# A six-stage decoder: scales of the quantised feed-forward on GpSimd with its output product one turn later, and another order in the sparse attention's set-up

## The chip, the core and the metric

One program runs on one core of a Trainium2 chip. The metric is the device time of the whole program in microseconds; lower is better. Engines are called as in the profile: PE (TensorE matrix products; PEld its weight loads), DVE (VectorE), ACT (ScalarE), POOL (GpSimd), SP (SyncE, which issues most transfers).

## What is computed

A decoder on x of 4 x 1024 tokens with 256 features. Six sub-layers follow one another, each added to x and followed by a layer norm. The change touches the third and the fourth:

```python
# third: every activation is rounded to 8 bits by its row's largest value, every weight to -1, 0, 1
def _bitlinear(x, w): return einsum('bsi,oi->bso', _act_quant(x), _weight_quant(w))
x = _layernorm(x + _bitlinear(silu(_bitlinear(x, w_gate)) * _bitlinear(x, w_up), w_down))

# fourth: three kinds of attention, weighted by a softmax gate, for each of the 4 sequences
q, k = rope(x @ Wq), rope(x @ Wk); v = x @ Wv
...   # 64 compressed keys and values, each a weighted sum of 16 tokens plus a position term
...   # importance = (sum of q over tokens) . compressed keys, top 2 blocks, 16 selected keys
g = softmax(x @ Wg + bg)
out = (g0 * attention(compressed) + g1 * attention(selected) + g2 * attention(window of 64)) @ Wo + bo
```

In the third, `_act_quant` multiplies by 127 / max|x| of the row, rounds, and divides again; in the fourth the importance is one row of 64 numbers for all tokens of a sequence.

## The kernel before

x stays in SBUF as `all_x` (features on partitions, tokens along a row). Each stage has its own instruction streams for the five engines, written out by hand and tied by semaphores (`wait_ge`, `then_inc`). Each engine works strictly in the written order, and a wait holds everything behind it on that engine. No scheduler reorders anything.

**Quantised feed-forward** (`quantised_ffn`, tiles `ffn_...`). 32 tiles of 128 tokens go through a software pipeline; all engines run the same count of turns, `step(k, j)`, in which they work on different tiles. In turn k DVE makes the gated product of tile k (`gated`, L1229: two halves of 512), takes its row maximum (L1234) and two small scale operations (L1196, L1198), then `back_h` (L1240: the scale that undoes the rounding, times the weight's mean), the rounding of tile k-1 (`quant_h`, L1247), the rounding of x for tile k+3 (`quant_x`, L1218), the scales of x for tile k+4 (`scale_x`, L1204, L1196, L1198), their two products with the weights' means (`back_x`, L1211, two instructions of one column each), and the residual add of tile k-2 (`add`, L1253). PE does the output product of tile k-2 first (`down`, L1064), then turns of x (L1023, L1032), the gate and up products of tile k+1 (L1044), the turn of the output (L1072) and of h (L1054). ACT rounds x (L1106) and h (L1129), scales the output (L1144), copies turned tiles (L1112, L1136) and applies silu (L1121). POOL only copies x tiles (L1184). `gate_up` waits for `gated` of the tile before, `down` for ACT's copy L1136, `add` for the turn L1072.

**Sparse attention** (`sparse_attention`, tiles `nsa_...`). For each of 4 sequences a set-up runs, and then 32 slots of attention (8 token tiles times 4 groups of heads) in a second pipeline. The set-up on PE: q and k projections with their rope (L1443, L1451), v and the gate's logits (L1465, eight token tiles in two alternating banks), the importance row (L1472), the turn of k (L1480), the position of the selected blocks (L1484), the compressed and selected values (L1489, L1490), the selected keys (L1494). Then come the first scores (L1514). DVE does the rope, then for each of two feature halves the sum of q (L1768) and the compressed keys (L1771, L1774, L1776), then top-2 (L1787, L1790), the picks (L1798), masks, and gates (L1808). ACT copies x for v (L1614, L1616), splits k by head parity (L1622, eight of them), moves v (L1626, L1627), the turned k (L1632), gate exponentials (L1634), compressed values (L1637) and at last the key tiles (L1646) for which L1514 waits. POOL copies q, k, v and mask of each token tile (from L1724) once the split, v, masks and gates are there. Before the first scores PE also waits until DVE has the selected values (L1816).

Of the kernel before, what the change touches and what calls it, by code (L numbers as in the profile page):

```python
# [946 lines left out]
def quantised_ffn(nc, xf, io, eps):  # L947
# [30 lines left out]
             "added h_half").split()  # L978
    s = {n: st.sem(n) for n in names}
    FIRST, LAST = -4, N + 1  # L980
# [32 lines left out]
    with nc.Block() as block:  # L1013
        @block.tensor
        def _(pe):
# [59 lines left out]
            def step(k, j):  # L1075
                down(k - 2)
                turn_x(k + 4, j)
                turn_xq(k + 2)
                gate_up(k + 1, (j + 1) % X)
                turn_o(k - 2)  # L1080
                turn_hq(k - 1)

# [17 lines left out]
        def _(act):  # L1100
# [45 lines left out]
            def step(k, j):  # L1146
                round_x(k + 3, (j + 3) % X)
                round_h(k - 1, (j - 1) % X)
                scale_o(k - 2, (j - 2) % X)
                copy_xq(k + 2, (j + 2) % X)  # L1150
                silu(k + 1, (j + 1) % X)
                copy_hq(k - 1)
# [21 lines left out]
        def _(pool):  # L1174
# [10 lines left out]

            for n in range(X):
                copy_x(n, n)
            with pool.Fori(0, N // X - 1) as i:
                for j in range(X):
                    copy_x(X * i + X + j, j)  # L1190

        @block.vector
        def _(dve):
# [12 lines left out]

            def back_x(n, u):
                if tile(n):
                    return
                for k in range(2):  # L1210
                    dve.tensor_scalar(xm[:, u, 3 + k:4 + k], xm[:, u, 1:2], wmean[:, k:k + 1], None, ALU.mult).then_inc(s["xscaled"], 1)  # L1211
# [25 lines left out]
            def back_h(n, u):  # L1237
                if tile(n):
                    return
                dve.tensor_scalar(hm[:, u, 3:4], hm[:, u, 1:2], wmean[:, 2:3], None, ALU.mult).then_inc(s["hscaled"], 1)  # L1240

# [14 lines left out]
            def step(k, j):  # L1256
                gated(k, j)
                back_h(k, j)
                quant_h(k - 1)
                quant_x(k + 3)  # L1260
                scale_x(k + 4, j)
                back_x(k + 4, j)
                add(k - 2)
# [15 lines left out]
            back_x(0, 0)  # L1279
            quant_x(0)  # L1280
            scale_x(1, 1)
            back_x(1, 1)
# [3 lines left out]
            back_x(2, 2)  # L1286
# [3 lines left out]
            back_x(3, 3)  # L1290
# [6 lines left out]
def sparse_attention(nc, xf, io, eps):  # L1297
# [120 lines left out]
    with nc.Block() as block:  # L1418
# [7 lines left out]
        def _(pe_):  # L1426
# [4 lines left out]
            with pe_.Fori(0, B) as b:  # L1431
# [54 lines left out]
                pe_.wait_ge(s["v_moved"], ONE + (b + 1) * 2 * NQ)  # L1486
                pe_.wait_ge(s["sel_done"], ONE + b * NQ + NQ)
                for i in range(NQ):
                    pe_.matmul(S_[:, 2, 0:D], picks[:, i, :], v[:, i + 1, :, 0:DH], start=i == 0, stop=False)  # L1489
                pe_.matmul(S_[:, 2, 0:D], pe_w[:], pe[:], start=False, stop=True).then_inc(s["cv_mm"], 1)  # L1490
# [1447 lines left out]
```

## Time and profile before

| what | us |
|---|---|
| median of 3 runs | 4777.89 (4775.39 to 4782.72) |
| profiled execution, its own time | 4782.34 |
| its span | 4780.5 |
| PE busy | 3847.8 (80%) |
| DVE busy | 3213.6 (67%) |
| ACT busy | 2027.6 (42%) |
| POOL busy | 489.6 (10%) |

The stages do not overlap except for early loads, so a microsecond gained inside one stage is a microsecond of the whole. Busy shares of the whole span mix six stages with different limits; for each of the two stages the time line of its own engines has to be read. In a time line, the bracket at the end of a row is the idle time of that engine before the row, and what ended it; rows of the same line that follow each other are merged, with their count behind the x. Matrix products overlap one another, so from one row to the next the start times count, not the durations.

### The profile page before, as it was taken

What the parts mean: (1) busy time and instruction counts of PE and PEld (TensorE: products, weight loads), DVE (VectorE), ACT (ScalarE), POOL (GpSimd) and SP (SyncE); (2) the same over time, 40 slices, a digit from 0 to 9 for tenths busy, and PEclk for the clock granted to TensorE, in tenths of its full rate; (3) what the DMA queues carried; (4) which work ended last, traced back from release to release, by engine and by line L of the source; (5) the groups of instructions that cost most, each with busy time, mean ns of one, the idle gap of its engine ahead of it and who ended that gap; (6) DMA issues with size and microseconds to landing.
All of it is one profiled execution on the core that took longest, in us unless ns stands there. A gap on an engine that the chain in (4) does not pass through costs nothing. (4 is left out here: it accounts for less than half of the span.)

```text
span 4780.5 us, 64134 instructions
## 1 busy us (share of the span) xinstructions
PE 3847.8 (80%) x19294; PEld 2538.8 (53%) x19310; DVE 3213.6 (67%) x7451; ACT 2027.6 (42%) x4467; POOL 489.6 (10%) x631
## 2 busy tenths in 40 slices
PE   6566666666676647678989888899998999999999
PEld 3354444454454434344555555434444777777776
DVE  4999999999999983876767676634445333333333
ACT  5344444444444413874655555556553111111112
POOL 1111111111111111111000001101110000000000
PEclk7667666666667657998989999999999999999999
DMA  0000000000000002000000000000003000000001
GB/s 20 6 8 9 7 10 7 7 8 7 10 7 9 7 6 70 1 22 10 1 1 1 1 1 1 23 0 0 0 0 132 9 9 8 2 10 9 9 5 66
DMA packets 53046, 62.70 MB, mean 13 GB/s; under 512 B 6319, under 2 KB 34657, under 8 KB 52016
## 3 DMA queue, kind: packets, MB, share of 16 engines
q1 hardware_dynamic: 50672, 58.53, 3.6%
q0 software_dynamic: 1024, 0.28, 0.2%
q8 instruction: 110, 1.80, 0.2%
q14 instruction: 152, 1.25, 0.1%
q10 hardware_dynamic: 1088, 0.84, 0.1%
HBM read 42.83 MB, written 16.25 MB: 12 GB/s over the span
## 5 line engine op out<-in xcount | busy, mean ns | idle before, releaser
L2698 DVE TENSOR_TENSOR mesa_far_products<-mesa_far_products 128x128 f32<-128x128 f32 (+22 forms) x656 | 400.6, 611 | 3.3
L2690 DVE TENSOR_TENSOR mesa_far_products<-mesa_U 128x1760 f32<-128x1760 f32 (+3 forms) x224 | 402.1, 1795 | 0.0
L1831 DVE TENSOR_REDUCE nsa_top<-nsa_scores 128x4 f32<-128x256 f32 (+2 forms) x384 | 181.8, 529 | 151.3 <-PE nsa_scores L1518 133.7
L2139 PE MATMUL mesa_bank<-mesa_identity,mesa_k_beta 128*128 128x128 f32 x64 | 21.2, 434 | 282.0 <-ACT mesa_solution L2289 282.0
L2181 PE MATMUL mesa_bank<-mesa_v,mesa_weights 128*128 128x16 f32 x1024 | 184.6, 323 | 74.9 <-DVE mesa_weights L2627 57.0
L2181 PEld LDWEIGHTS mesa_bank<-mesa_v,mesa_weights 128*128 128x128 f32 x1024 | 182.4, 271 | 110.7 <-DVE mesa_weights L2627 84.4
L2130 PE MATMUL mesa_bank<-mesa_kk,all_x 128*128 128x136 f32 x1024 | 205.0, 360 | 41.6 <-issue 33.7
L2114 PE MATMUL mesa_bank<-mesa_log_f_upto,mesa_after 128*128 128x512 f32 x256 | 225.3, 978 | 6.1 <-ACT all_x L2341 5.2
L2341 ACT ACTIVATE all_x<-mesa_bank 128x512 f32<-128x512 f32 x128 | 76.0, 597 | 361.4 <-DVE mesa_weights L2627 333.4
L2130 PEld LDWEIGHTS mesa_bank<-mesa_kk,all_x 128*128 128x128 f32 x1024 | 185.8, 259 | 61.6 <-issue 59.2
L2198 PE MATMUL mesa_bank<-mesa_identity,mesa_o_normed 128*128 128x128 f32 x64 | 21.8, 444 | 227.2 <-POOL mesa_o_normed L2517 227.2
L509 ACT ACTIVATE ffn_hidden_b<-ffn_hidden_b,ffn_row_scales 128x256 f32<-128x256 f32 x128 | 65.0, 508 | 327.3 <-DVE ffn_hidden_b L567 327.3
L509 ACT ACTIVATE ffn_hidden_a<-ffn_hidden_a,ffn_row_scales 128x256 f32<-128x256 f32 x128 | 64.9, 507 | 323.1 <-DVE ffn_hidden_a L567 323.1
L1843 DVE TENSOR_TENSOR nsa_prob<-nsa_scores,nsa_top 128x384 f32<-128x384 f32 (+2 forms) x512 | 192.0, 434 | 4.4
L2351 ACT COPY mesa_A<-mesa_bank 128x272 f32<-128x272 f32 x256 | 162.3, 634 | 73.3 <-PE mesa_bank L2130 69.7
L770 PE MATMUL slot_bank<-slot_slots,slot_whhT 128*128 128x512 f32 x384 | 175.3, 592 | 0.0
L567 DVE TENSOR_TENSOR ffn_u<-ffn_u,ffn_bank 128x256 f32<-128x256 f32 x128 | 53.9, 421 | 164.8 <-PE ffn_bank L418 164.8
L2139 PEld LDWEIGHTS mesa_bank<-mesa_identity,mesa_k_beta 128*128 128x128 f32 x64 | 9.2, 202 | 288.6 <-issue 168.5
L1650 ACT ACTIVATE nsa_prob<-nsa_prob 128x1088 f32<-128x1088 f32 x128 | 142.2, 1111 | 40.8 <-DVE nsa_prob L1843 38.4
L2334 ACT ACTIVATE mesa_log_f_upto<-mesa_upto,mesa_log_f 128x128 f32<-128x128 f32 x512 | 153.1, 387 | 0.8
L1656 ACT COPY nsa_probT<-nsa_turned 128x512 f32<-128x512 f32 x256 | 138.3, 589 | 21.0 <-PE nsa_turned L1532 11.7
L1532 PE MATMUL nsa_turned<-nsa_identity,nsa_prob 128*128 128x128 f32 x1024 | 146.8, 289 | 0.0
(492 smaller groups left out, 9692.2 us busy)
## 6 DMA issues: line engine op xcount, KB each, us to landing
x_out<-all_x SPq DMA_DIRECT2D x16, 512.0 KB, 7.0
all_x<-x_out SPq DMA_DIRECT2D x15, 512.0 KB, 7.3
mesa_x_chunk<-in_x SPq DMA_DIRECT2D x32, 128.0 KB, 2.5
mesa_x_residual<-in_x SPq DMA_DIRECT2D x32, 128.0 KB, 2.5
x_out<-mesa_wo_out SPq DMA_DIRECT2D x32, 128.0 KB, 2.2
x_out<-ffn_x_tile SPq DMA_DIRECT2D x7, 512.0 KB, 3.1
ffn_h_w<-in_h1T SPq DMA_DIRECT2D x3, 1024.0 KB, 11.2
ffn_h_w<-in_h2T SPq DMA_DIRECT2D x3, 1024.0 KB, 15.9
```

The costliest lines, as they stand in the source:

```text
L770: mm = pe.matmul(bank[q][:], whhT[:, c, rows[g]], cur[:, c, x], start=c == 0, stop=stop and c == C - 1)
L1532: mm = pe_.transpose(T_[:, half, j * QT:(j + 1) * QT], prob[:, u, o:o + P], ident[:])
L1650: act.activation(prob[:, c % 2, :], prob[:, c % 2, :], ACT.Exp, scale=float(DH) ** -0.5).then_inc(s["exp_done"], 1)
L1831: dve.tensor_reduce(mx[:, u, r, :], S_[:, :, cols], AX.X, ALU.max).then_inc(s["max_done"], 1)
L1843: dve.tensor_tensor(dst[r][:, heads, :], S_[:, heads, cols], mx[:, u, r, heads].unsqueeze(2).to_broadcast([P, heads.stop - heads.start, co ...
L2114: pe.matmul(bk[d % 2][:], after[:], grouped(lfU[:], d), start=True, stop=False)
L2130: mm = pe.matmul(bk[2 + k % 2][:, e * TRI:(e + 1) * TRI], dec[:, u, q, d, j, :], kk[:, head(d, j), :], start=True, stop=True)
L2181: mm = pe.matmul(bk[7][:, h * DH:(h + 1) * DH], pm[:, d % 2, j * L:(j + 1) * L], vs[:, u, q, h * DH:(h + 1) * DH], start=d == 0 and j == 0 ...
L2334: act.activation(lfU[:, h, :], upto[:], ACT.Copy, scale=lf[:, u, q, h:h + 1]).then_inc(s["lfu_done"], 1)
L2351: act.copy(AY[:, u, 0:TRI, q * H + h0:q * H + h0 + 2].rearrange("p m e -> p e m"), src).then_inc(s["a_moved"], 1)
L2690: a = step(dve.tensor_tensor(far_p[:, 0:rows * size, :].rearrange("p (i j) s -> p i j s", i=rows), U[:, 0:rows, r:DH + 1, :], U[:, r, 0:ro ...
L2698: a = step(dve.tensor_tensor(far_p[:, 0:half * size, :], far_p[:, 0:half * size, :], far_p[:, (left - half) * size:left * size, :], ALU.add))
```

## The change

In the feed-forward, `back_x` and `back_h` leave DVE and become one POOL instruction each (`back_x` with two columns in one). POOL now runs the same turns as the other engines. On PE `down` of tile k-2 goes from the turn's first place to its last, and the output's turn, scaling and residual add are those of tile k-3; the pipeline has one more turn at its end. On ACT the copy L1136 of tile k-1 at the turn's end becomes that of tile k-2 in its middle. On DVE the add comes right behind `gated`, and `scale_x` ahead of `quant_x`.

In the attention's set-up, the two sums of q go from DVE to ACT (an activation with an accumulator, between the copies of the rope). ACT splits k after the turned k and the gate exponentials instead of ahead of v. PE makes the selected keys ahead of the compressed values, which now go into the bank `nsa_out`, and its wait for the selected values moves from ahead of the first scores to the third slot.

```diff
--- before.py
+++ after.py
@@ -1183,11 +1183,32 @@
+            def back_x(n, u):
+                if tile(n):
+                    return
+                pool.wait_ge(s["xstep"], ONE + 2 * n + 1)
+                pool.sem_inc(s["carrier"], 1)
+                pool.tensor_scalar(xm[:, u, 3:5], wmean[:, 0:2], xm[:, u, 1:2], None, ALU.mult).then_inc(s["xscaled"], 2)
+
+            def back_h(n, u):
+                if tile(n):
+                    return
+                pool.wait_ge(s["hstep"], ONE + 2 * n + 1)
+                pool.sem_inc(s["carrier"], 1)
+                pool.tensor_scalar(hm[:, u, 3:4], hm[:, u, 1:2], wmean[:, 2:3], None, ALU.mult).then_inc(s["hscaled"], 1)
+
+            def step(k, j):
+                if not tile(k + X):
+                    copy_x(k + X, j)
+                back_h(k - 1, (j - 1) % X)
+                back_x(k + 3, (j + 3) % X)
-            with pool.Fori(0, N // X - 1) as i:
-                for j in range(X):
-                    copy_x(X * i + X + j, j)
+            pool.wait_ge(s["wm_done"], ONE + 1)
+            for n in range(X - 1):
+                back_x(n, n)
+            steps(pool, step)
...
@@ -1255,12 +1265,10 @@
             def step(k, j):
                 gated(k, j)
-                back_h(k, j)
+                add(k - 3)
                 quant_h(k - 1)
+                scale_x(k + 4, j)
                 quant_x(k + 3)
-                scale_x(k + 4, j)
-                back_x(k + 4, j)
-                add(k - 2)
...
@@ -1073,12 +1073,12 @@
                 mm.then_inc(s["o_turned"], 1)
             def step(k, j):
-                down(k - 2)
                 turn_x(k + 4, j)
                 turn_xq(k + 2)
+                turn_o(k - 3)
                 gate_up(k + 1, (j + 1) % X)
-                turn_o(k - 2)
                 turn_hq(k - 1)
+                down(k - 2)
             pe.wait_ge(s["ident_here"], ONE + 16)
...
@@ -1145,11 +1145,11 @@
             def step(k, j):
                 round_x(k + 3, (j + 3) % X)
+                scale_o(k - 3, (j - 3) % X)
                 round_h(k - 1, (j - 1) % X)
-                scale_o(k - 2, (j - 2) % X)
+                copy_hq(k - 2)
                 copy_xq(k + 2, (j + 2) % X)
                 silu(k + 1, (j + 1) % X)
-                copy_hq(k - 1)
             def round_w(k):
...
@@ -1483,20 +1487,19 @@
                 pe_.wait_ge(s["posf"], ONE + b + 1)
                 pe_.matmul(S_[:, 1, 0:2], ones[:], pos0[:], start=True, stop=True).then_inc(s["pos_mm"], 1)
-                pe_.wait_ge(s["v_moved"], ONE + (b + 1) * 2 * NQ)
                 pe_.wait_ge(s["sel_done"], ONE + b * NQ + NQ)
-                for i in range(NQ):
-                    pe_.matmul(S_[:, 2, 0:D], picks[:, i, :], v[:, i + 1, :, 0:DH], start=i == 0, stop=False)
-                pe_.matmul(S_[:, 2, 0:D], pe_w[:], pe[:], start=False, stop=True).then_inc(s["cv_mm"], 1)
                 pe_.wait_ge(s["ktok_moved"], ONE + (b + 1) * NQ)
                 for c in range(C):
                     for i in range(NQ):
                         mm = pe_.matmul(T_[:, 2, c * SEL:(c + 1) * SEL], ktok[:, i, c * P:(c + 1) * P], picks[:, i, NB:NB + SEL],
                                         start=i == 0, stop=i == NQ - 1)
                 mm.then_inc(s["selk_mm"], 1)
+                pe_.wait_ge(s["v_moved"], ONE + (b + 1) * 2 * NQ)
+                pe_.wait_ge(s["x_added"], ONE + C * NQ * b)
+                for i in range(NQ):
+                    pe_.matmul(O_[:, 0:D], picks[:, i, :], v[:, i + 1, :, 0:DH], start=i == 0, stop=False)
+                pe_.matmul(O_[:, 0:D], pe_w[:], pe[:], start=False, stop=True).then_inc(s["cv_mm"], 1)
                 pe_.wait_ge(s["kc_split"], ONE + 8 * (b + 1))
-                pe_.wait_ge(s["vsel_done"], ONE + NG * (b + 1))
-                pe_.wait_ge(s["vcs_moved"], ONE + 2 * (b + 1))
                 pe_.wait_ge(s["mask_done"], ONE + b * NQ + NQ)
                 pe_.wait_ge(s["gate_done"], ONE + 3 * (b + 1))
...
@@ -1590,6 +1593,9 @@
                         turn_back(n, c - 3, wo_of, added)
                     elif wo_of is not None:
                         through_wo(wo_of)
+                    if p == 2:
+                        pe_.wait_ge(s["vsel_done"], ONE + NG * (b + 1))
+                        pe_.wait_ge(s["vcs_moved"], ONE + 2 * (b + 1))
                     if 2 <= p <= LAST + 2:
                         weigh(n, c - 2)
                     if 1 <= p <= LAST + 1:
...
@@ -1612,15 +1618,12 @@
                     if r == 1:
                         act.wait_ge(s["v_mm"], ONE + b * NQ)
                         act.copy(xb[:, 0, :], xf[:, 0, bass.ts(b, S)]).then_inc(s["x_copied"], 1)
+                    if r in (5, 6):
+                        act.wait_ge(s["roped"], ONE + b * 8 + 2 * (r - 4))
+                        act.wait_ge(s["qsum_done"], ONE + b * C + r - 5)
+                        act.activation(kw_prod[:], qT[:, r - 5, :], ACT.Copy, accum_out=qsum[:, r - 5:r - 4]).then_inc(s["qsum_done"], 1)
                     if r == 3:
                         act.copy(xb[:, 1, :], xf[:, 1, bass.ts(b, S)]).then_inc(s["x_copied"], 1)
-                for r in range(4):
-                    m, t = r // 2, r % 2
-                    x = slice(t * W, (t + 1) * W)
-                    act.wait_ge(s["roped"], ONE + b * 8 + 5 + r)
-                    for par in range(2):
-                        act.activation(keo[:, m, par, PAD + t * W:PAD + (t + 1) * W], kr[:, m, x], ACT.Copy,
-                                       scale=parity[:, par:par + 1]).then_inc(s["k_split"], 1)
                 for i in range(NQ):
                     act.wait_ge(s["v_mm"], ONE + b * NQ + i + 1)
                     act.copy(v[:, i + 1, :, 0:DH], S_[:, 2 + i % 2, 0:D].rearrange("p (h d) -> p h d", h=H)).then_inc(s["v_moved"], 1)
...
@@ -1632,9 +1635,13 @@
                     act.copy(ktok[:, i, :], T_[:, i % 2, 0:D]).then_inc(s["ktok_moved"], 1)
                 act.wait_ge(s["g_shift"], ONE + b + 1)
                 act.activation(ge[:], gl[:], ACT.Exp).then_inc(s["g_exp"], 1)
-                act.wait_ge(s["cv_mm"], ONE + b + 1)
-                for u in range(2):
-                    act.copy(vcp_t[0:NB, u, :, 0, 0:DH], S_[0:NB, 2, 0:D].rearrange("p (h d) -> p h d", h=H)).then_inc(s["vcs_moved"], 1)
+                for r in range(4):
+                    m, t = r // 2, r % 2
+                    x = slice(t * W, (t + 1) * W)
+                    act.wait_ge(s["roped"], ONE + b * 8 + 5 + r)
+                    for par in range(2):
+                        act.activation(keo[:, m, par, PAD + t * W:PAD + (t + 1) * W], kr[:, m, x], ACT.Copy,
+                                       scale=parity[:, par:par + 1]).then_inc(s["k_split"], 1)
                 act.wait_ge(s["selk_mm"], ONE + b + 1)
                 act.copy(kcomp[:, :, NB:CS], T_[:, 2, 0:C * SEL].rearrange("p (c m) -> p c m", c=C)).then_inc(s["selk_moved"], 1)
                 act.wait_ge(s["selk_moved"], ONE + b + 1)
...
@@ -1644,6 +1651,9 @@
                         dst = k_t[:, u].rearrange("p (c e) k -> p c e k", c=C)[:, :, par, :]
                         for at, part in ((slice(0, NB), slice(0, NB)), (slice(WIN, KEYS), slice(NB, CS))):
                             act.activation(dst[:, :, at], kcomp[:, :, part], ACT.Copy, scale=parity[:, par:par + 1]).then_inc(s["kc_split"], 1)
+                act.wait_ge(s["cv_mm"], ONE + b + 1)
+                for u in range(2):
+                    act.copy(vcp_t[0:NB, u, :, 0, 0:DH], O_[0:NB, 0:D].rearrange("p (h d) -> p h d", h=H)).then_inc(s["vcs_moved"], 1)
                 act.sem_inc(s["carrier"], 1)
                 def exps(n, c):
                     act.wait_ge(s["shifted"], LATE + SHIFTS * (n * NG + c + 1))
...
@@ -1765,8 +1775,7 @@
                 dve.wait_ge(s["imp_mm"], ONE + b)
                 dve.wait_ge(s["kc_split"], ONE + 8 * b)
                 for c in range(C):
-                    dve.tensor_reduce(qsum[:, c:c + 1], qT[:, c, :], AX.X, ALU.add).then_inc(s["qsum_done"], 1)
-
+                    dve.wait_ge(s["qsum_done"], ONE + b * C + C)
                     dve.wait_ge(s["kc_red"], ONE + b * C + c)
                     dve.tensor_tensor(kw_prod[:].rearrange("p (n k) -> p n k", k=16), kr[:, c, :].rearrange("p (n k) -> p n k", k=16),
                                       wkc[:].unsqueeze(1).to_broadcast([P, NB, 16]), ALU.mult).then_inc(s["kc_w"], 1)
...
@@ -1812,7 +1821,7 @@
                 dve.wait_ge(s["vcs_moved"], ONE + 2 * (b + 1))
                 for g in range(NG):
                     c, _, par = head(g, 0)
-                    src = S_[NB:P, 2, c * P:(c + 1) * P].rearrange("p (h e d) -> p h e d", h=G, e=2)[:, :, par, :]
+                    src = O_[NB:P, c * P:(c + 1) * P].rearrange("p (h e d) -> p h e d", h=G, e=2)[:, :, par, :]
                     dve.tensor_tensor(vsel[:, g, :, 0:DH], src, own_sel.unsqueeze(2).to_broadcast([G * SEL, G, DH]), ALU.mult) \
                         .then_inc(s["vsel_done"], 1)
                 dve.wait_ge(s["gate_done"], ONE + 3 * (b + 1))
```

The order that results on PE in the feed-forward, one turn of the unrolled start, before: `ffn_out` from `ffn_w_tern` is the output product, `ffn_xT` and `ffn_xqT_bank` are turned x, `ffn_out` from `ffn_identity` is the turned output, `ffn_hqT_bank` the turned h.

```order
L1064 MATMUL ffn_out<-ffn_w_tern,ffn_h_quantisedT 128x256 x8
L1023 MATMUL ffn_xT<-ffn_identity,ffn_x_tile 128x128 x2
L1032 MATMUL ffn_xqT_bank<-ffn_identity_b,ffn_x_quantised 128x128 x2
L1044 MATMUL ffn_gate<-ffn_w_tern,ffn_x_quantisedT 128x512 x4
L1044 MATMUL ffn_up<-ffn_w_tern,ffn_x_quantisedT 128x512 x4
L1072 MATMUL ffn_out<-ffn_identity,ffn_o 128x128 x2
L1054 MATMUL ffn_hqT_bank<-ffn_identity_b,ffn_h_quantised 128x128 x8
```

The same turn on PE after:

```order
L1023 MATMUL ffn_xT<-ffn_identity,ffn_x_tile 128x128 x2
L1032 MATMUL ffn_xqT_bank<-ffn_identity_b,ffn_x_quantised 128x128 x2
L1072 MATMUL ffn_out<-ffn_identity,ffn_o 128x128 x2
L1044 MATMUL ffn_gate<-ffn_w_tern,ffn_x_quantisedT 128x512 x4
L1044 MATMUL ffn_up<-ffn_w_tern,ffn_x_quantisedT 128x512 x4
L1054 MATMUL ffn_hqT_bank<-ffn_identity_b,ffn_h_quantised 128x128 x8
L1064 MATMUL ffn_out<-ffn_w_tern,ffn_h_quantisedT 128x256 x8
```

The output product stands last in the turn, and the output's turn ahead of gate and up.

DVE in one turn of the feed-forward, before:

```order
L1229 SCALAR_TENSOR_TENSOR ffn_h<-ffn_up,ffn_x_scales,ffn_silu 128x512 x2
L1234 TENSOR_REDUCE ffn_h_scales<-ffn_h 128x1
L1196 TENSOR_SCALAR ffn_h_scales<-ffn_h_scales 128x1
L1198 RECIPROCAL ffn_h_scales<-ffn_h_scales 128x1
L1240 TENSOR_SCALAR ffn_h_scales<-ffn_h_scales,ffn_w_mean 128x1
L1247 TENSOR_SCALAR ffn_h_quantised<-ffn_h_rounded 128x1024
L1218 TENSOR_SCALAR ffn_x_quantised<-ffn_x_rounded 128x256
L1204 TENSOR_REDUCE ffn_x_scales<-ffn_xT 128x1
L1196 TENSOR_SCALAR ffn_x_scales<-ffn_x_scales 128x1
L1198 RECIPROCAL ffn_x_scales<-ffn_x_scales 128x1
L1211 TENSOR_SCALAR ffn_x_scales<-ffn_x_scales,ffn_w_mean 128x1 x2
L1253 TENSOR_TENSOR all_x<-all_x,ffn_out 128x2x128
```

And after:

```order
L1244 SCALAR_TENSOR_TENSOR ffn_h<-ffn_up,ffn_x_scales,ffn_silu 128x512 x2
L1249 TENSOR_REDUCE ffn_h_scales<-ffn_h 128x1
L1217 TENSOR_SCALAR ffn_h_scales<-ffn_h_scales 128x1
L1219 RECIPROCAL ffn_h_scales<-ffn_h_scales 128x1
L1263 TENSOR_TENSOR all_x<-all_x,ffn_out 128x2x128
L1257 TENSOR_SCALAR ffn_h_quantised<-ffn_h_rounded 128x1024
L1225 TENSOR_REDUCE ffn_x_scales<-ffn_xT 128x1
L1217 TENSOR_SCALAR ffn_x_scales<-ffn_x_scales 128x1
L1219 RECIPROCAL ffn_x_scales<-ffn_x_scales 128x1
L1233 TENSOR_SCALAR ffn_x_quantised<-ffn_x_rounded 128x256
```

The three small products with `ffn_w_mean` (L1240, and L1211 twice) are gone from it; the rest is there, with the add further up.

PE in the attention's set-up, from the importance row on, before:

```order
L1472 MATMUL nsa_scores<-nsa_k_comp,nsa_q_sum 1x64 x2
L1480 MATMUL nsa_turned<-nsa_identity,nsa_kT 128x128 x16
L1483 REGISTER_ALU
L1484 MATMUL nsa_scores<-nsa_top_start,nsa_ones 128x2
L1486 ISA
L1489 MATMUL nsa_scores<-nsa_v,nsa_comp_and_selected 128x256 x8
L1490 MATMUL nsa_scores<-nsa_pe,nsa_pe_w 128x256
L1491 ISA
L1494 MATMUL nsa_turned<-nsa_comp_and_selected,nsa_k_token 128x16 x16
```

And after:

```order
L1476 MATMUL nsa_scores<-nsa_k_comp,nsa_q_sum 1x64 x2
L1484 MATMUL nsa_turned<-nsa_identity,nsa_kT 128x128 x16
L1487 REGISTER_ALU
L1488 MATMUL nsa_scores<-nsa_top_start,nsa_ones 128x2
L1491 ISA
L1494 MATMUL nsa_turned<-nsa_comp_and_selected,nsa_k_token 128x16 x16
L1497 ISA
L1498 ISA
L1500 MATMUL nsa_out<-nsa_v,nsa_comp_and_selected 128x256 x8
L1501 MATMUL nsa_out<-nsa_pe,nsa_pe_w 128x256
```

The selected keys (L1494 in both) have changed places with the compressed and selected values.

## Rows read from the trace of the kernel before

**Rows 1.** Feed-forward's loop: busy us of PE, PEld, DVE, ACT, POOL; granted clock; DMA.

```profile
1975.00:2110.00 135.00, 100.36 (x757) 65.07 (x769) 127.18 (x352) 112.98 (x179) 7.64 (x19) 1.00 0.00 0
```

**Rows 2.** Time line of DVE, one turn: start us, us, row [idle before].

```profile
2044.96 1.41 DVE L1229 SCALAR_TENSOR_TENSOR ffn_h<-ffn_up,ffn_x_scales,ffn_silu 128x512 f32<-128x512 f32 x2
...
2047.99 0.19 DVE L1240 TENSOR_SCALAR ffn_h_scales<-ffn_h_scales,ffn_w_mean 128x1 f32<-128x1 f32 x1
2048.10 0.68 DVE L1247 TENSOR_SCALAR ffn_h_quantised<-ffn_h_rounded 128x1024 bf16<-128x1024 f32 x1
2048.70 0.28 DVE L1218 TENSOR_SCALAR ffn_x_quantised<-ffn_x_rounded 128x256 bf16<-128x256 f32 x1
...
2049.62 0.32 DVE L1211 TENSOR_SCALAR ffn_x_scales<-ffn_x_scales,ffn_w_mean 128x1 f32<-128x1 f32 x2
2049.85 0.41 DVE L1253 TENSOR_TENSOR all_x<-all_x,ffn_out 128x256 f32 x1
2050.18 0.74 DVE L1229 SCALAR_TENSOR_TENSOR ffn_h<-ffn_up,ffn_x_scales,ffn_silu 128x512 f32<-128x512 f32 x1
```

**Rows 3.** Time line of ACT in that turn, its only idle time.

```profile
2044.28 1.01 ACT L1136 COPY ffn_h_quantisedT<-ffn_hqT_bank 128x1024 bf16<-128x1024 bf16 x1 [0.82 <-PE ffn_hqT_bank L1054]
```

**Rows 4.** Time line of PE in that turn, its only idle time.

```profile
2045.34 1.05 PE L1064 MATMUL ffn_out<-ffn_w_tern,ffn_h_quantisedT 128*128 128x256 bf16 x8 [1.10 <-ACT ffn_h_quantisedT L1136]
```

**Rows 5.** Time line of all engines at the feed-forward's start.

```profile
1942.23 1.23 DVE L1269 TENSOR_SCALAR ffn_w_tern<-ffn_w_float 128x2048 bf16<-128x2048 f32 x1
1942.32 1.39 POOL L1184 COPY ffn_x_tile<-all_x 128x256 f32 x1 [2.81 <-PE ffn_xT L1023]
...
1943.37 0.49 DVE L1218 TENSOR_SCALAR ffn_x_quantised<-ffn_x_rounded 128x256 bf16<-128x256 f32 x1
```

**Rows 6.** Time line of POOL in the turn of Rows 2.

```profile
2046.79 0.40 POOL L1184 COPY ffn_x_tile<-all_x 128x256 f32 x1 [4.82 <-PE ffn_xT L1023]
```

**Rows 7.** Time line of DVE, the feed-forward's last add.

```profile
2124.98 0.42 DVE L1253 TENSOR_TENSOR all_x<-all_x,ffn_out 128x256 f32<-128x256 f32 x1 [4.68 <-PE ffn_out L1072]
```

**Rows 8.** Time line of PE, set-up of the second sequence.

```profile
2416.27 7.20 PE L1465 MATMUL nsa_scores<-nsa_wv_and_wg,nsa_x_row 128*128 128x259 f32 x24 [2.43 <-ACT nsa_gate_logit L1627]
2423.40 0.38 PE L1472 MATMUL nsa_scores<-nsa_k_comp,nsa_q_sum 128*1 128x64 f32 x4
...
2427.06 0.38 PE L1484 MATMUL nsa_scores<-nsa_top_start,nsa_ones 1*128 1x2 f32 x2
2429.27 3.69 PE L1489 MATMUL nsa_scores<-nsa_v,nsa_comp_and_selected 128*128 128x256 f32 x16 [1.83 <-DVE nsa_comp_and_selected L1798]
...
2433.52 3.74 PE L1494 MATMUL nsa_turned<-nsa_comp_and_selected,nsa_k_token 128*128 128x16 f32 x32
2440.42 1.09 PE L1514 MATMUL nsa_scores<-nsa_mask_tile,nsa_identity_b 128*128 128x272 bf16 x4 [3.16 <-ACT nsa_k_tile L1646]
```

**Rows 9.** View of one line, L1514: PE's idle time before it, and times.

```profile
  ACT nsa_k_tile L1646: 12.6, 4
```

**Rows 10.** Time line of PE, set-up of the third sequence.

```profile
2653.38 5.29 PE L1489 MATMUL nsa_scores<-nsa_v,nsa_comp_and_selected 128*128 128x256 f32 x16 [1.83 <-DVE nsa_comp_and_selected L1798]
```

**Rows 11.** Time line of DVE, set-up of the second sequence.

```profile
2414.72 1.22 DVE L1768 TENSOR_REDUCE nsa_q_sum<-nsa_qT 128x1 f32<-128x1024 f32 x1 [0.19 <-DVE nsa_kT L1763]
2415.85 1.22 DVE L1771 TENSOR_TENSOR nsa_k_weighted<-nsa_kT,nsa_wk_comp 128x1024 f32<-128x1024 f32 x1
...
2422.16 0.25 DVE L1776 TENSOR_SCALAR nsa_k_comp<-nsa_k_comp,nsa_pe_sum 128x64 f32<-128x64 f32 x1
```

**Rows 12.** Time line of ACT, set-up of the second sequence.

```profile
2410.32 0.59 ACT L1611 COPY nsa_rope_raw<-nsa_turned 128x512 f32<-128x512 f32 x1 [1.99 <-PE nsa_turned L1443]
2410.80 5.09 ACT L1622 ACTIVATE nsa_k_even_odd<-nsa_kT,nsa_head_parity 128x512 f32<-128x512 f32 x8
...
2427.44 0.23 ACT L1634 ACTIVATE nsa_gate_exp<-nsa_gate_logit 128x24 f32<-128x24 f32 x1
...
2437.61 2.12 ACT L1646 ACTIVATE nsa_k_tile<-nsa_k_comp,nsa_head_parity 128x128 f32<-128x128 f32 x8
```

More of the change, by code:

```diff
@@ L977, in quantised_ffn @@
              "xqT_done gu_done silu_done h_done hmax hstep hscaled hr_done hq_done h_turned hqT_done down_done o_done o_turned "
-             "added h_half").split()
+             "added h_half carrier").split()
     s = {n: st.sem(n) for n in names}
-    FIRST, LAST = -4, N + 1
+    LAST = N + 2
     def cols(n):
@@ L1205, in scale_x @@
                 scales(n, xm[:, u, :], s["xmax"], s["xstep"])
[L1207 to L1211, printed above, removed]
             def quant_x(n):
@@ L1235, in gated @@
                 scales(n, hm[:, u, :], s["hmax"], s["hstep"])
[L1237 to L1240, printed above, removed]
             def quant_h(n):
@@ L1278, in _ @@
             dve.reciprocal(wscale[:], wmean[:]).then_inc(s["wscale_done"], 1)
-            back_x(0, 0)
             quant_x(0)
             scale_x(1, 1)
-            back_x(1, 1)
             clip_w(0)
@@ L1285, in _ @@
             scale_x(2, 2)
-            back_x(2, 2)
             clip_w(1)
@@ L1289, in _ @@
             scale_x(3, 3)
-            back_x(3, 3)
             clip_w(2)
```

## The prediction

> **What bounds the kernel now.** The stages run one after another, so each of the two that change is read by itself. I began with the busy times inside the feed-forward's loop [rows 1]: DVE is busy for 127.2 of 135 us, and the granted clock of PE is 1.00, its upper level (2.4 GHz), all along. The time line of one turn then shows why. From one gated product to the next are 2050.18 - 2044.96 = 5.22 us, and DVE has no idle row in between [rows 2]; the 6% that are missing in its busy time are the short pauses between small instructions that depend on each other. ACT has one gap of 0.82 in the turn [rows 3], so its work takes 5.22 - 0.82 = 4.40. PE has one of 1.10 [rows 4], so 4.12. DVE sets the turn.
>
> In the attention's set-up nobody is busy throughout; there the time line of PE is to be read for its gaps [rows 8]. PE stands 2.43 behind ACT's copies of v, because ACT does the eight splits of k first, 5.09 us of them [rows 12]. It stands 1.83 for DVE's picks, which hang on the importance row. It stands 3.16 ahead of the first scores for ACT's key tiles, which need the selected keys, PE's last product of the set-up. The third gap comes in all four set-ups: 12.6 us in four waits [rows 9].
>
> **Feed-forward: DVE.** Three small instructions leave DVE. What they are worth is the time from their start to the next row's start, not their duration: 2048.10 - 2047.99 = 0.11 for `back_h`, 2049.85 - 2049.62 = 0.23 for the pair of `back_x` [rows 2]. The turn becomes 5.22 - 0.34 = 4.88. There are 31 turns between the first and the last gated product: 31 x 0.34 = 10.5 us.
>
> Is anything late next? ACT needs 4.40 and keeps 0.48. Its one wait for PE (the turned h) goes, since the copy now takes the tile of the turn before. In its place comes a wait for the output product, which PE now does last in its turn: PE turns h when DVE has rounded it, 0.68 after the start of that row, and then makes the product in 1.05 [rows 2, 4]. By an estimate that walks the turn through with these durations, the scaled output starts some 0.3 later than ACT could begin it; 4.40 + 0.3 = 4.7 still fits below 4.88. The ring from DVE's rounding over PE's turn and product and ACT's scaling and rounding back to DVE's rounding closes, by the same walk, in about 4.2, also below. So I hold DVE to be the bound at 4.88, with only 0.2 to 0.5 to spare.
>
> POOL gets two more instructions in a turn beside its copy of 0.40 [rows 6]. POOL never showed one-column products. Their nearest row is that copy of 256 columns, an upper end of 0.4 each; the lower end is near 0. Even three times 0.4 is a quarter of the turn, and the results are wanted a turn or more later (silu of tile k+3 comes in turn k+2), so on POOL itself they cost nothing. If that cover were gone, ACT and DVE would stand by what POOL lacks.
>
> What they do to DVE is less sure. When a POOL copy lay beside DVE's weight rounding, it took 1.39 instead of 0.40, and the DVE instruction behind it, which began while POOL was still at work, took 0.49 instead of 0.28 [rows 2, 5, 6]. So each made the other wait, and one meeting cost DVE 0.21. In the new turn the product for x falls beside DVE's rounding of x (L1218), the one for h at the turn's middle. None meeting is 0, one meeting in every turn 31 x 0.21 = 6.5. I take 0.5 in all, near the lower end: POOL's copy at 2046.79 lies within the turn of rows 2, and L1247 and L1218 show no delay there [rows 2, 6].
> The Trainium skill, page "SBUF — State Buffer", section "SBUF: two separate sides", says that GpSimd and a VectorE instruction in a two-port mode take a shared pair of ports as an exclusive lock, for a whole instruction. The stretched copy agrees. By that rule a turn loses up to one POOL instruction per meeting, and the sum would be the second rival's below.
>
> The pipeline has one more turn at its end. The last add waited 4.68 for the chain of product, scaling and turn [rows 7]; the added turn puts some of that once more at the end: between 0 and 4.7. The end's turns, where x work is over, get shorter too because PE no longer stands for ACT. I take +1.0. Sum for the feed-forward: -10.5 + 0.5 + 1.0 = -9.0, from -11 to -3.
>
> **Set-up: the sums of q.** DVE drops two reductions, 2415.85 - 2414.72 = 1.13 each, 2.26 together; its last compressed key came at 2422.16 + 0.25 = 2422.41, and comes at 2420.15 [rows 11]. ACT takes them over: eight splits of 512 columns took 5.09, 0.64 each, so 1024 columns are some 1.3. ACT has a gap of 1.99 ahead of each rope copy [rows 12], and both sums fall into one, so they cost nothing; without that cover they would delay the rope by 1.3 each.
>
> **Set-up: v and the importance row.** With the splits behind it, ACT moves v at once, and PE's 2.43 gap goes [rows 8]. The importance row starts at 2423.40. It comes at 2423.40 - 2.43 = 2420.97 if the rest of the v products stays as slow as it was, and at 2420.2, bound by DVE, if it doesn't. So everything up to the picks moves by 2.4 to 3.2.
>
> **Set-up: selected keys first.** The picks let PE go on at 2429.27 minus this, 2426.1 to 2426.8. Both lots of products together take 2440.42 - 3.16 - 2429.27 = 7.99 in either order, so PE is through at 2434.1 to 2434.8. In the new order the keys are there after 3.74 [rows 8], at 2429.8 in the earlier case. ACT ends its gate exponential at 2427.67 - 3.2 = 2424.5 and the splits 5.09 later, 2429.6; then the copy of the keys and the tiles, 0.3 + 2.12 [rows 12], until 2432.3. That is 1.8 ahead of PE's end, so the gap of 3.16 closes. POOL's copies start with the end of the splits and have 4.5 us for five copies of the kind of rows 6 (0.40 each; twice as long would still do). The compressed values' way over ACT and DVE now lies beside the first scores, since PE asks for them only in the third slot. What is late next is PE itself.
>
> A set-up gains 3.16 + 2.4 to 3.2 = 5.6 to 6.4, four of them 22.4 to 25.6. The third one had PE's slow stretch (1.2 GHz level) not in the v products but in the compressed values, 5.29 instead of 3.69 [rows 8, 10]; where a slow stretch vanishes with the gaps, up to 1.6 more. I take 25.5, and 20 to 30 as bounds.
>
> **Sum.** The profiled execution took 4782.34, 0.1% above the median of 4777.89: 4782.3 - 9.0 - 25.5 = 4747.8 in its terms, and 4743 for the median.
>
> **The rivals.**
> *Feed-forward stays at its pace.* The slack of ACT and PE is only 0.2 to 0.5, and if the ring through the later output product is longer than I walked it, the turn is 5.1 to 5.2 again. Against it stand the sums of rows 3 and 4. Then only the set-ups gain: 4777.9 - 25.5 = 4752.
> *The shared port.* Three POOL instructions in a turn, each costing DVE 0.21 as in rows 5, are 0.63 against 0.34 won: the feed-forward is 31 x 0.29 = 9 slower, and the total 4777.9 + 9 - 25.5 = 4761. Against it: POOL's copy in the steady turn delays no row there, and one-column products hold anything only briefly.
> *The set-up turns out half.* If the splits, now late on ACT, hold POOL's tiles or the key tiles beyond PE's end, the gap stays in part; with 13 from the set-ups it is 4756. The 1.8 of slack speak against it. If the new order gave nothing there at all, the feed-forward's 9 alone would leave 4769.
> *Slower.* PE falls to the 1.2 GHz level within the feed-forward's loop, as its waits now lie elsewhere. Its 4.12 of work would be 8.24 a turn, 3.36 more than DVE's 4.88. If all 31 turns were so, this is +104, and the total 4777.9 + 104 - 34.5 = 4847; from a third of the turns on (34.5 / 104) the change is slower than before. Against it: the clock is at 1.00 with PE at work for 4.12 of 5.22 us, and the share rises to 4.12 of 4.88.
>
> **How the numbers follow.** Forecast, both parts within their bounds: 0.72, 4736 to 4751. Feed-forward gains nothing, 0.10. Shared port in full, 0.04. Set-up half or less, 0.09, of which a third gains nothing there. Slower, 0.03. The rest, 0.02, is for gains beyond the bounds. The range that leaves out no more than two in ten goes from 4733 to 4758. A measurement of this kernel can tell 0.2% (10 us) from no change, so faster means below 4768: 0.94. Within 0.2%: 0.03. Slower by more: 0.03.
>
> **What would show it.** In the feed-forward: the distance from one gated product to the next 4.88, no idle row on DVE, ACT's gap moved ahead of the scaled output, PE's gap ahead of the turn of h; the rounding of x (L1218, in the new kernel L1233) at 0.28 (if 0.4 to 0.5, the port rival). In the set-up: v products without the 2.43 gap, importance row 2.4 to 3.2 earlier against the first rope product, and first scores right behind the last product of the values. If a new wait of PE for ACT or POOL stands ahead of the first scores, the step of the key tiles was wrong; if DVE waits for PE or ACT in the loop, the step of the slack was.

## The result, and the profile after

| what | before, us | after, us |
|---|---|---|
| median of 6 runs each | 4778.07 (4774.17 to 4782.72) | 4756.59 (4752.69 to 4760.17) |
| profiled execution, its own time | 4782.34 | 4754.84 |
| its span | 4780.5 | 4753.0 |
| DVE busy | 3213.6 | 3196.3 |
| POOL busy | 489.6 | 501.5 |

The ratio is 0.995, with a 95% interval of 0.994 to 0.996: faster by 21.5 us at the medians, where 34.5 were forecast. The profiled executions differ by 27.5, since that of before lies 4.3 above its median and that of after 1.8 below. All that follows is read in these two executions, so it places 27.5 us, not 21.5.

Outside of what the next two tables split, 0.2 us of the difference came before the feed-forward, 0.2 before its first `gated`, 0.2 between the two stages and 0.5 behind the sparse attention. The first table splits the feed-forward (the starts of `gated` are the marks), the second the sparse attention, from the first product of q to the first scores, and from those to the next sequence (or the next stage).

| feed-forward | before | after | change | forecast |
|---|---|---|---|---|
| first 4 turns, written out | 19.93 | 18.25 | -1.68 | -1.4 |
| 24 turns of the loop | 126.80 | 124.57 | -2.23 | -8.2 |
| last 3 turns, written out | 13.63 | 13.13 | -0.50 | -1.0 |
| last `gated` to last add | 13.60 | 16.56 | +2.96 | +1.0 |
| sum | 173.96 | 172.51 | -1.45 | -9.0, with 0.5 for the port |

One residual add (0.32) that stood in the first part before now stands in the last. So the first part gained 0.3 less than it seems, and the last lost 0.3 less.

| sequence | to first scores, before / after | the rest, before / after | change |
|---|---|---|---|
| 1 | 51.36 / 49.40 | 172.86 / 169.34 | -5.48 |
| 2 | 51.88 / 49.33 | 172.75 / 169.17 | -6.13 |
| 3 | 52.96 / 49.29 | 172.35 / 169.19 | -6.83 |
| 4 | 52.94 / 49.29 | 175.19 / 172.40 | -6.44 |
| sum | | | -24.9, forecast -25.5 |

So nearly the whole gain is the sparse attention's, and only half of that lies where the forecast put it: 11.8 us in the set-ups and 13.0 behind the first scores.

**The feed-forward's steady turn.** The time line of DVE in the changed kernel (start us, us, row; in brackets the idle time before it and what ended it), one turn of the loop and the start of the next:

```profile
2046.70 1.41 DVE L1244 SCALAR_TENSOR_TENSOR ffn_h<-ffn_up,ffn_x_scales,ffn_silu 128x512 f32<-128x512 f32 x2
2048.21 1.22 DVE L1249 TENSOR_REDUCE ffn_h_scales<-ffn_h 128x1 f32<-128x1024 f32 x1
...
2049.65 0.17 DVE L1219 RECIPROCAL ffn_h_scales<-ffn_h_scales 128x1 f32<-128x1 f32 x1
2049.78 0.42 DVE L1263 TENSOR_TENSOR all_x<-all_x,ffn_out 128x256 f32 x1
2050.11 0.69 DVE L1257 TENSOR_SCALAR ffn_h_quantised<-ffn_h_rounded 128x1024 bf16<-128x1024 f32 x1
...
2051.36 0.16 DVE L1219 RECIPROCAL ffn_x_scales<-ffn_x_scales 128x1 f32<-128x1 f32 x1
2051.44 0.29 DVE L1233 TENSOR_SCALAR ffn_x_quantised<-ffn_x_rounded 128x256 bf16<-128x256 f32 x1
2052.12 1.41 DVE L1244 SCALAR_TENSOR_TENSOR ffn_h<-ffn_up,ffn_x_scales,ffn_silu 128x512 f32<-128x512 f32 x2 [0.39 <-POOL ffn_x_scales L1191]
```

This answers to rows 2. The three small products are gone and nothing of ACT or PE stands in their place. But two distances have grown: reciprocal to add is 0.13, where `back_h` stood 0.11 and its reciprocal 0.08 ahead of it, and L1233 to `gated` is 0.68 in this turn, the last of its four. In the other turns it is 0.31 to 0.33 (0.36 in the loop's last). In turns written out the distance behind L1233 is only 0.20 to 0.21. Turns come in a pattern of four, 5.26, 5.07, 5.06 and 5.42, together 20.81. Before, the four were 5.22 three times and 5.52 once, 21.18. That is 0.09 a turn won, not 0.34.

The two other engines of the turn, on the same scale, first ACT and then PE, which answer to rows 3 and 4:

```profile
2046.71 0.56 ACT L1106 ACTIVATE ffn_x_rounded<-ffn_xT,ffn_magic,ffn_x_scales 128x256 f32<-128x256 f32 x1 [0.49 <-DVE ffn_x_quantised L1233]
```

```profile
2045.80 0.62 PE L1054 MATMUL ffn_hqT_bank<-ffn_identity_b,ffn_h_quantised 128*128 128x128 bf16 x8 [0.61 <-DVE ffn_h_quantised L1257]
```

Both wait for DVE, so DVE is still the bound.

**The set-up of the second sequence**, time line of PE in the changed kernel, which answers to rows 8:

```profile
2404.70 7.17 PE L1469 MATMUL nsa_scores<-nsa_wv_and_wg,nsa_x_row 128*128 128x259 f32 x32
2413.28 0.38 PE L1476 MATMUL nsa_scores<-nsa_k_comp,nsa_q_sum 128*1 128x64 f32 x4 [1.41 <-DVE nsa_k_comp L1785]
...
2419.14 5.28 PE L1494 MATMUL nsa_turned<-nsa_comp_and_selected,nsa_k_token 128*128 128x16 f32 x32 [1.82 <-DVE nsa_comp_and_selected L1807]
2424.25 5.49 PE L1500 MATMUL nsa_out<-nsa_v,nsa_comp_and_selected 128*128 128x256 f32 x16
...
2430.30 0.64 PE L1517 MATMUL nsa_scores<-nsa_mask_tile,nsa_identity_b 128*128 128x272 bf16 x4
...
2434.60 1.10 PE L1517 MATMUL nsa_scores<-nsa_mask_tile,nsa_identity_b 128*128 128x272 bf16 x4 [3.00 <-DVE nsa_prob L1852]
...
2436.85 1.69 PE L1535 MATMUL nsa_turned<-nsa_identity,nsa_prob 128*128 128x128 f32 x8
...
2439.91 0.87 PE L1517 MATMUL nsa_scores<-nsa_mask_tile,nsa_identity_b 128*128 128x272 bf16 x4 [1.01 <-DVE nsa_prob L1852]
...
2442.56 1.09 PE L1535 MATMUL nsa_turned<-nsa_identity,nsa_prob 128*128 128x128 f32 x8
...
2444.44 0.87 PE L1517 MATMUL nsa_scores<-nsa_mask_tile,nsa_identity_b 128*128 128x272 bf16 x4 [0.43 <-DVE nsa_prob L1852]
```

The gaps of 2.43 and 3.16 are gone, as forecast. New against rows 8 is that the two lots of products take 5.28 and 5.49 where they took 3.74 and 3.69.

### The profile page after: what moved, and what is told of

It reads as the page before. It is cut to its first block and busy times, and to the rows that moved or that the text cites. A ratio compares the mean times of both kernels' runs of the same rounds, so it can differ in the third digit from the quotient of the medians.

```text
span 4753.0 us, 64240 instructions
## 1 busy us (share of the span) xinstructions
PE 3844.5 (81%) x19294; PEld 2535.6 (53%) x19310; DVE 3196.3 (67%) x7347; ACT 2036.9 (43%) x4483; POOL 501.5 (11%) x695
## 5 line engine op out<-in xcount | busy, mean ns | idle before, releaser
L1535 PE MATMUL nsa_turned<-nsa_identity,nsa_prob 128*128 128x128 f32 x1024 | 142.3, 283 | 0.0
```

The source lines that it names most:

```text
L1535: mm = pe_.transpose(T_[:, half, j * QT:(j + 1) * QT], prob[:, u, o:o + P], ident[:])
```

## What tells the causes apart: comparisons inside the two traces

No further kernel was run: every comparison below lies within the two executions, where the same instructions stand under two conditions. What only an edit could decide is named as open.

**The loop's loss: the port shared with GpSimd, or DVE's own queue?** Theory Q: in front of an instruction with several waits and with addresses that depend on the turn, DVE's queue has work to do, which runs unseen behind a long instruction and shows behind a short one. Theory P: GpSimd's small products keep DVE from memory. The turns written out ahead of the loop tell them apart, since they have the same instructions in the same order on DVE and POOL, but constants for the turn's numbers. Under Q the loss is missing there, under P it is the same. All engines of the changed kernel, first in the last turn written out, then in a turn of the loop:

```profile
1963.39 0.17 DVE L1219 RECIPROCAL ffn_x_scales<-ffn_x_scales 128x1 f32<-128x1 f32 x1
1963.47 0.29 DVE L1233 TENSOR_SCALAR ffn_x_quantised<-ffn_x_rounded 128x256 bf16<-128x256 f32 x1
1963.56 0.36 POOL L1191 TENSOR_SCALAR ffn_x_scales<-ffn_w_mean,ffn_x_scales 128x2 f32<-128x2 f32 x1 [0.56 <-DVE ffn_x_scales L1219]
...
1966.62 0.16 DVE L1219 RECIPROCAL ffn_h_scales<-ffn_h_scales 128x1 f32<-128x1 f32 x1
1966.70 0.40 DVE L1263 TENSOR_TENSOR all_x<-all_x,ffn_out 128x256 f32<-128x256 f32 x1
...
2046.38 0.29 DVE L1233 TENSOR_SCALAR ffn_x_quantised<-ffn_x_rounded 128x256 bf16<-128x256 f32 x1
2046.47 0.36 POOL L1191 TENSOR_SCALAR ffn_x_scales<-ffn_w_mean,ffn_x_scales 128x2 f32<-128x2 f32 x1 [1.40 <-DVE ffn_x_scales L1219]
```

In both, POOL's product starts 0.09 behind L1233 and takes 0.36. `gated` starts at 1963.68 in the first, 0.21 behind L1233, and at 2046.70 in the second, 0.32 behind it. Reciprocal to add is 0.08 at 1966.62 and in all four turns of the end, and 0.12 to 0.23 in all 24 of the loop. In three of four loop turns GpSimd's product for h starts behind the delayed add (at 2049.82, the add at 2049.78), so it can't be what delays it. P is refuted as the cause of these distances. The queue's own records in the changed kernel show what Q needs. The view of one line, for the waits of `gated` (L1239, L1241, L1242) and for the add (L1263); columns are line, queue, operation, count, shortest/median/longest in ns, first and last start in us:

```profile
L1239 DVEq FUSED_REGOPS  x24: 46/46/53, 1968.6 to 2088.0; - x24
...
L1241 DVEq FUSED_REGOPS  x24: 46/46/53, 1968.7 to 2088.1; - x24
...
L1242 DVEq ALU_OP  x24: 40/40/40, 1968.8 to 2088.2; - x24
...
L1263 DVEq FUSED_REGOPS  x24: 64/72/81, 1971.9 to 2091.3; - x24
```

They come 24 times, once in each turn of the loop and never in a turn written out. Ahead of the first half of `gated` stand three of them, 46 + 46 + 40 = 132 ns of work. L1241 has one more, of 40 ns, for the second half; in the changed kernel it starts behind the first half. The same view, limited to the turn at 2046, and then to the turn of rows 2 in the kernel before, places the three (the last column is their start):

```profile
L1239 DVEq FUSED_REGOPS  x1: 46/46/46, 2046.4 to 2046.4; - x1
...
L1242 DVEq ALU_OP  x1: 40/40/40, 2046.6 to 2046.6; - x1
```

```profile
L1224 DVEq FUSED_REGOPS  x1: 46/46/46, 2049.7 to 2049.7; - x1
...
L1227 DVEq ALU_OP  x1: 40/40/40, 2049.9 to 2049.9; - x1
```

They come 0.1 apart. In the changed kernel the first starts right behind L1233 (2046.38), the third at 2046.6, and `gated` 0.1 behind it, at 2046.70. In the kernel before, the third starts at 2049.9 and `gated` only at 2050.18: DVE was still at the add. The same records stood in both kernels. Before, the add lay in front of `gated` (start to start 0.33, in the loop and out of it alike), now a rounding of 0.20 does.

The Trainium skill, page "Perfetto Trace Analysis", section "Per-engine timelines", says that a VectorE instruction is pushed into a wait queue and the sequencer then goes on to the next, and that its reported time begins when the engine starts on it. The records agree: the queue's work lies in time beside the engine's rows and costs nothing until it ends last.

The return of the loop works in the same way. It added 0.30 ahead of `gated` before (0.61 to 0.64 instead of 0.33, [rows 2] show the plain case) and adds 0.37 now (0.68 to 0.71 instead of 0.32). In that turn the profile names POOL's L1191 as what ended the wait. The time line shows that this can't be the product waited for: `gated` needs the scale of its own tile, made three turns earlier, and L1191 at 2051.52 has only the last signal. The three records lie at 2051.8 to 2052.0 there, just ahead of `gated` at 2052.12.

The sum closes. In four turns 4 x 0.34 = 1.36 were forecast and 21.18 - 20.81 = 0.37 came, so 0.99 is missing. Reciprocal to add gives 0.23 + 0.14 + 0.12 + 0.12 - 4 x 0.08 = 0.29 of it. L1233 to `gated` gives 0.33 + 0.31 + 0.32 + 0.69 - 4 x 0.20 = 0.85, less the 0.29 that the loop's return had cost before: 0.56. Another 0.09 stands ahead of L1233 in one turn of four (0.17 from the reciprocal instead of 0.08). Together 0.94. In the turn with the 0.17, the first behind the loop's return, the queue has one record of 40 ns more ahead of the add and one ahead of L1233 (L1262 and L1231, six times each). That this queue work is the cause is read from two conditions within the traces, written out and in the loop, and from where the records lie; no edit was run to confirm it.

Open: whether an order that puts a long instruction back in front of `gated` (the add of tile k-3 as the last of the turn) really gets back part of the 0.24 a turn (0.94 in four). That edit wasn't run, nor one that makes GpSimd's products twice.

**Did GpSimd and DVE meet at all?** They did, but it was GpSimd that stood. Rows of the changed kernel, first a product of GpSimd with DVE idle, then one that starts behind DVE's rounding of h:

```profile
1943.83 0.29 POOL L1191 TENSOR_SCALAR ffn_x_scales<-ffn_w_mean,ffn_x_scales 128x2 f32<-128x2 f32 x1 [4.30 <-DVE ffn_x_scales L1219]
...
1962.14 0.69 DVE L1257 TENSOR_SCALAR ffn_h_quantised<-ffn_h_rounded 128x1024 bf16<-128x1024 f32 x1
1962.23 0.77 POOL L1198 TENSOR_SCALAR ffn_h_scales<-ffn_h_scales,ffn_w_mean 128x1 f32<-128x1 f32 x1 [2.54 <-DVE ffn_h_scales L1219]
```

GpSimd's product for h took 0.77 instead of 0.30 in all three turns in which it started 0.09 behind that rounding, and ended 0.17 behind it. Its product for x takes 0.29 to 0.30 without the rounding of x beside it and 0.36 behind its start, and ends 0.16 behind it. DVE's rows hardly changed: the rounding of x is 0.29 beside GpSimd (0.32 in the one turn of four where both start together) and 0.28 without it.

**The drain.** The end of the feed-forward in the changed kernel, DVE and then PE:

```profile
2106.55 1.40 DVE L1244 SCALAR_TENSOR_TENSOR ffn_h<-ffn_up,ffn_x_scales,ffn_silu 128x512 f32<-128x512 f32 x2
...
2114.63 0.42 DVE L1263 TENSOR_TENSOR all_x<-all_x,ffn_out 128x256 f32<-128x256 f32 x1 [4.05 <-PE ffn_out L1072]
...
2119.38 0.42 DVE L1263 TENSOR_TENSOR all_x<-all_x,ffn_out 128x256 f32<-128x256 f32 x1 [3.43 <-PE ffn_out L1072]
2123.11 0.42 DVE L1263 TENSOR_TENSOR all_x<-all_x,ffn_out 128x256 f32<-128x256 f32 x1 [3.31 <-PE ffn_out L1072]
```

```profile
2107.15 1.04 PE L1064 MATMUL ffn_out<-ffn_w_tern,ffn_h_quantisedT 128*128 128x256 bf16 x8
...
2110.87 1.01 PE L1054 MATMUL ffn_hqT_bank<-ffn_identity_b,ffn_h_quantised 128*128 128x128 bf16 x8 [1.68 <-ACT ffn_h_quantisedT L1136]
2111.68 1.91 PE L1064 MATMUL ffn_out<-ffn_w_tern,ffn_h_quantisedT 128*128 128x256 bf16 x8
...
2119.95 1.87 PE L1064 MATMUL ffn_out<-ffn_w_tern,ffn_h_quantisedT 128*128 128x256 bf16 x8 [0.61 <-DVE all_x L1263]
```

The kernel before had these rows there, beside the add of rows 7:

```profile
2118.10 0.70 DVE L1247 TENSOR_SCALAR ffn_h_quantised<-ffn_h_rounded 128x1024 bf16<-128x1024 f32 x1 [2.57 <-ACT ffn_h_rounded L1129]
2119.88 0.42 DVE L1253 TENSOR_TENSOR all_x<-all_x,ffn_out 128x256 f32<-128x256 f32 x1 [1.08 <-PE ffn_out L1072]
```

```profile
2121.80 1.89 PE L1064 MATMUL ffn_out<-ffn_w_tern,ffn_h_quantisedT 128*128 128x256 bf16 x8 [1.10 <-ACT ffn_h_quantisedT L1136]
```

Behind the last `gated`, DVE now stands 4.05 + 0.21 + 3.43 + 3.31 = 11.00, where it stood 2.57 + 1.08 + 4.68 = 8.33 before. With nothing left to fill PE, ACT's copy L1136 now stands behind the rounding of the next h, and the turn L1054 has to wait 1.68 for it, since both use the one bank. These 2.67 us of waits are most of the +2.96; the rest is about the size of the add that moved here. A part of the waits is the lower clock, since the output products now take 1.04, 1.91, 1.38 and 1.87. But it isn't new: before they took 1.05, 1.60 and 1.89, and from the last `gated` to the last add the granted clock is 0.72 in both kernels. Over the 1.04 of a fast one the products lose some 2.0 now and 1.4 before, so the clock's part of the loss is some 0.6.

**Set-ups: where did 3 us each go, and where did 3 come from?** The windows of both kernels around the second set-up; columns are the stretch, its length, busy us (instructions) of PE, PEld, DVE, ACT and POOL, the granted clock, and the DMA share. Before:

```profile
2429.00:2441.00 12.00, 8.57 (x53) 7.33 (x54) 2.56 (x18) 2.94 (x11) 4.62 (x10) 0.88 0.00 1
2438.30:2458.60 20.30, 14.33 (x84) 8.06 (x85) 9.23 (x24) 6.98 (x16) 0.00 (x0) 0.50 0.00 1
2459.00:2470.00 11.00, 10.77 (x133) 6.73 (x136) 7.10 (x19) 7.46 (x16) 0.00 (x0) 1.00 0.01 1
```

And after:

```profile
2419.00:2430.30 11.30, 11.16 (x51) 9.63 (x51) 1.78 (x13) 5.74 (x15) 4.62 (x10) 0.70 0.01 1
2421.20:2427.80 6.60, 6.60 (x24) 5.89 (x24) 0.00 (x0) 3.54 (x12) 3.90 (x9) 0.50 0.00 0
2430.30:2440.00 9.70, 5.69 (x36) 3.11 (x36) 6.48 (x20) 3.17 (x6) 0.00 (x0) 0.82 0.00 0
2434.80:2438.00 3.20, 3.20 (x18) 1.80 (x17) 1.03 (x4) 1.11 (x1) 0.00 (x0) 0.50 0.00 0
2440.00:2450.00 10.00, 8.98 (x102) 5.33 (x102) 6.47 (x17) 6.37 (x14) 0.00 (x0) 1.00 0.01 2
```

Before, the products ran at the upper level, and from within the gap of 3.16 on, over the first three slots, PE was at 0.50 (the 1.2 GHz level) for more than 20 us. Now there are two shorter stretches at 0.50: one of almost 7 us over the selected keys and values, one of more than 3 us in the first two slots. The products of keys and values take 2430.30 - 2419.14 = 11.16 instead of the 7.99 forecast, +3.17, which eats up what the closed gap of 3.16 had freed; that the two are equal is chance. In return the attention's first slots run mostly at the upper level: from the first to the fourth scores it took 2458.27 - 2440.42 = 17.85 before, with the turn L1532 at 1.97, and takes 2444.44 - 2430.30 = 14.14 now, with that turn (L1535) at 1.69 in the second slot and 1.09 from the third on. Before, these slots read:

```profile
2451.42 1.10 PE L1514 MATMUL nsa_scores<-nsa_mask_tile,nsa_identity_b 128*128 128x272 bf16 x4 [0.47 <-DVE nsa_prob L1843]
...
2455.75 1.97 PE L1532 MATMUL nsa_turned<-nsa_identity,nsa_prob 128*128 128x128 f32 x8
...
2458.27 0.81 PE L1514 MATMUL nsa_scores<-nsa_mask_tile,nsa_identity_b 128*128 128x272 bf16 x4
```

In the last three sequences the changed set-ups are alike within 0.04 us, with products of 11.16; in the first the products take 12.79. A rival is that the first slots gained from something else (the wait for the selected values, moved to the third slot). It has little room. The distances between scores were 5.69, 5.31 and 6.85 before and are 4.30, 5.31 and 4.53 now. In the third, rows of the same shape shrink, as 1.97 to 1.09, although PE now stands 0.43 for DVE, a wait that wasn't there before; in the first, PE's two rows shrink from 2.31 to 1.30, start to end, and its wait for DVE from 3.38 to 3.00. The low stretch began 2.2 to 2.8 us ahead of the first scores in all four sequences before, and the longer of the two lies over the products in all four now, so it belongs to the order of the work and not to chance. Why PE falls to the lower level just there is not shown. What share each of the three edits has (sums, late splits, keys first) is open, as none was run alone.

## Why the prediction came out as it did

- **Sum.** 34.5 us forecast, 21.5 measured at the medians, 27.5 between the profiled executions. The 6.0 between these two can't be placed. The median of 4756.6 lies within the range of 4733 to 4758, but only 1.4 from its end, and above the 4736 to 4751 that stood for the case with both parts within their bounds. The feed-forward's gain of 1.45 lies outside its bounds of 3 to 11. That the time fell into the range is owed to the range's margin and to the attention's first slots, and is partly luck.
- **`back_h` and `back_x` are worth 0.34 a turn, hence 4.88.** This step failed inside the loop: 0.09 a turn, over 24 turns. The turns written out show that the arithmetic on starts was right: from 1963.68 to L1233 at 1968.35 is 4.67, with the 0.20 to the next start it makes 4.87. What the step left out is that the change also puts other instructions in front of `gated` and of the add, and that both have queue work. Rows 2 showed no such work, since it was hidden; the view of one line would have. It also took 5.22 for every turn, while one in four took 5.5.
- **Nothing of ACT and PE late next, slack 0.2 to 0.5.** Held. ACT's gap is 0.49, but ahead of its rounding of x, for DVE's L1233 that is now last, and not ahead of the scaled output. PE's is ahead of the turn of h, as said. The exception is the written-out end, where one `gated` waited 0.94 for the silu, behind a scaled output that stood 1.14 for the product.
- **POOL's products.** They take 0.36 and 0.30, inside the bounds of 0 to 0.4, and cost POOL's other work nothing. The 0.5 for meetings was too much: L1233 has a median of 0.29 and a longest of 0.32, and 0.49 never came. The rival of the shared port, three times 0.21 a turn for DVE, didn't come. The rule that the prediction took from the Trainium skill, page "SBUF — State Buffer", section "SBUF: two separate sides", is not against this trace: one side holds the ports for a whole instruction. The prediction let DVE be the one that stands, and here GpSimd started second and stood (0.77 instead of 0.30).
- **The extra turn at the end, +1.0.** Mis-sized: +2.96, inside its bounds of 0 to 4.7, of which 0.3 is only the add that moved. The copy that now stands behind a rounding, and the lower clock over one more product, were not thought of.
- **Rival "stays at its pace".** Its number for the feed-forward, no gain, is near what came (1.45), but by another mechanism than the ring through ACT and PE that it named.
- **Sums of q on ACT.** Held: 1.06 + 0.19 each in gaps of 1.99. It was bound by DVE, as one of the two cases had it: PE stands 1.41 for the compressed keys. The importance row came 3.6, 2.6, 2.1 and 2.1 earlier against the first product of q, forecast 2.4 to 3.2. The later sequences had had no slow v products to lose.
- **v without its gap, keys first, no wait before the first scores.** Held, each at its place. ACT's key tiles were ready at 2424.76 + 2.12 = 2426.9, 3.4 before PE's end, where 1.8 were counted.
- **7.99 for both lots of products, so 5.6 to 6.4 for a set-up.** Failed: 11.16, and a gain of 2.0 to 3.7 up to the first scores. The forecast allowed a slow stretch to vanish, not to come at another place. The total of 24.9 is within its bounds of 20 to 30 because the slow stretch over the first slots became shorter, which gave 2.8 to 3.6 a sequence that nothing in the prediction accounts for. The size of the total was right by luck: a loss of 3.17 and a gain of about 3 that were both unforeseen cancelled.

## What to carry to other kernels

Removing small instructions from a loop gains their start-to-start time only if what then stands in front of the next instruction is still long enough to cover the queue's register work; look at the queue's own records, and at turns written out beside turns of the loop. Order a turn so that instructions with many waits or turn-dependent addresses follow long ones. And where PE has slow stretches, a new order can put them over other work: beside the forecast with all products at the upper level, work out one with the products near them at the lower.

## What the runs showed of the hardware that was not expected

- DVE's queue does 46 ns and 40 ns of register work for waits of a loop turn, and 64 to 81 ns for the add; 132 ns in three records ahead of `gated`, which take about 0.3 us from the first's start to that of `gated`, none of it in turns written out. The loop's return costs 0.30 on top where an instruction with a start-to-start distance of 0.33 stands in front, and 0.37 with one of 0.20.
- The low clock stretch behind each set-up did not vanish with 5.6 us of PE's gaps. In the second sequence one of more than 20 us became two, of almost 7 and more than 3 us, and the longer lies over the set-up's last products. Products of 263 ns (L1494, median) then took 374, and those of 379 ns (L1489, now L1500) took 611.
- A GpSimd product that starts 0.09 behind a rounding of DVE behaves as if it stood until that is over: it took 0.77 instead of 0.30 beside the rounding of h (three times) and 0.36 instead of 0.29 beside that of x, and ended 0.16 to 0.17 behind DVE's row. DVE's own row grew by 0.01.
